# A decoder's attention on one core: each projection of a group of four batch elements in two halves, at two places of TensorE's slots

**Profile.** One profiled execution on the slowest core, in us unless ns is written; L12 is line 12 of the kernel. 1 busy time (PEld: TensorE's weight loads), 2 busy tenths in 40 slices (PEclk: granted clock), 3 DMA queues, 4 the chain that ended last, 5 costly groups with the idle time before them and its releaser, 6 DMA issues. The chain is left out here.

```text
span 2413.8 us, 73413 instructions
## 1 busy us (share of the span) xinstructions
PE 1826.5 (76%) x30382; PEld 1233.4 (51%) x30382; DVE 1377.6 (57%) x3155; ACT 1126.1 (47%) x1614; POOL 1147.7 (48%) x1049
## 2 busy tenths in 40 slices
PE   5888889999679756766666633899989999985364
PEld 2555566666467556444444421555555555544253
DVE  3777763645377694644455524777775444435753
ACT  2777765757324300433343411666666666651012
POOL 3454543444125401677777742677775333312015
PEclk9999985969559855888888865999999999995556
DMA  5444443434221101343333234333334343324113
GB/s 163 141 141 139 154 131 97 137 113 133 72 70 35 35 1 54 61 77 66 64 66 65 40 37 121 101 125 125 121 115 128 112 117 116 115 85 136 27 46 55
DMA packets 224079, 225.65 MB, mean 93 GB/s; under 512 B 60896, under 2 KB 170264, under 8 KB 223768
## 3 DMA queue, kind: packets, MB, share of 16 engines
q1 hardware_dynamic: 198424, 201.54, 27.6%
q0 software_dynamic: 25344, 19.62, 6.2%
HBM read 143.05 MB, written 78.42 MB: 92 GB/s over the span
## 5 line engine op out<-in xcount | busy, mean ns | idle before, releaser
L478 DVE TENSOR_REDUCE A_row_max<-A_ps_ring 128x8 bf16<-128x1024 f32 (+1 forms) x512 | 516.5, 1009 | 318.4 <-PE A_ps_ring L564 314.8
L379 ACT ACTIVATE A_probs<-A_ps_ring 128x1024 f32<-128x1024 f32 (+1 forms) x512 | 524.7, 1025 | 306.4 <-PE A_ps_ring L643 303.4
L661 PE MATMUL A_ps_o<-A_probs,A_v_ones 128*32 128x128 f32 (+1 forms) x8192 | 353.9, 294 | 16.9 <-POOL A_probs L366 15.2
L1564 POOL DMA_INDIRECT M_experts_rows<-table,M_index x144 | 161.4, 1121 | 258.2 <-issue 257.6
L1578 POOL DMA_INDIRECT acc<-M_experts_res,M_index x128 | 203.6, 1590 | 89.5 <-DVE M_experts_res L1675 51.6
L661 PEld LDWEIGHTS A_ps_o<-A_probs,A_v_ones 128*32 128x32 f32 (+1 forms) x8192 | 204.7, 114 | 78.6 <-POOL A_probs L366 18.0
L579 PE MATMUL A_ps_ring<-A_q_parts,A_k_parts 32*128 32x128 f16 x4096 | 216.6, 226 | 0.0
L643 PE MATMUL A_ps_ring<-A_max_rows,sel 32*128 32x128 bf16 x4096 | 212.9, 225 | 0.0
L564 PE MATMUL A_ps_ring<-A_k_parts,A_q_parts 32*128 32x128 f16 (+1 forms) x4096 | 192.2, 214 | 21.6 <-ACT A_probs L379 17.7
L1701 DVE TENSOR_TENSOR M_experts_hid<-M_experts_act_g,M_experts_ps_u 128x512 f32<-128x512 f32 x128 | 87.8, 686 | 206.0 <-ACT M_experts_act_g L1635 205.7
L1635 ACT ACTIVATE M_experts_act_g<-M_experts_ps_g 128x512 f32<-128x512 f32 x128 | 76.0, 595 | 255.6 <-PE M_experts_ps_u L1740 255.6
(11 more groups left out here) (231 smaller groups left out, 4119.9 us busy)
## 6 DMA issues: line engine op xcount, KB each, us to landing
A_q_parts<-parts_q SPq DMA_DIRECT2D x128, 256.0 KB, 3.2
parts_q<-A_q_both SPq DMA_DIRECT2D x64, 256.0 KB, 2.2
A_k_parts<-parts_k SPq DMA_DIRECT2D x64, 256.0 KB, 3.2
numerators<-A_raw SPq DMA_DIRECT2D x64, 256.0 KB
A_outT<-numerators SPq DMA_DIRECT2D x64, 256.0 KB, 3.2
A_outT<-reciprocals SPq DMA_DIRECT2D x64, 256.0 KB, 3.2
A_k_parts<-parts_k SPq DMA_DIRECT2D x64, 154.0 KB, 2.8
parts_k<-A_k_both SPq DMA_DIRECT2D x32, 256.0 KB, 2.9
```

Source lines behind the costliest of these rows:

```text
L379: nc.scalar.activation(probs[0:nk, n % 4, :], ring[0:nk, (2 * s) % 3].rearrange("p j n -> p (j n)"), ACT.Exp, scale=scale).then_inc(exp_do ...
L478: nc.vector.tensor_reduce(row_max[:, b % 2, 2 * half:2 * half + 2, 0:4], ring[:, (2 * s + 1) % 3, :, 0:4 * nk].rearrange("p j (g k) -> p j ...
L661: ins = mm(ps_o[32 * g:32 * g + VW, j * P:(j + 1) * P], v_ones[0:nk, q % 3, r, 4 * j + g, :], probs[0:nk, n % 4, (4 * jj + g) * P:(4 * jj ...
L1564: nc.gpsimd.indirect_dma_start(out=rows[:, q, t, :], out_offset=None, in_=table, in_offset=bass.IndirectOffsetOnAxis(ap=index[:, e, at:at ...
```

**Starting point.**

| | before |
|---|---|
| device time, median of 3 runs | 2425.88 us (2402.97 to 2428.09) |
| the profiled execution, its own time | 2415.54 us |
| its span | 2413.8 us |
| PE busy over the span | 1826.5 us (76%) |
| DVE, ACT, POOL busy over the span | 1377.6, 1126.1, 1147.7 us |
| PE busy in 40 to 300 us (A0), granted clock | 221.86 of 260 us, 1.00 |
| PE busy in 300 to 560 us (A1), granted clock | 244.35 of 260 us, 0.76 |
| PE busy in 1480 to 1740 us (A2), granted clock | 233.00 of 260 us, 0.93 |
| PE busy in 1780 to 2040 us (A3), granted clock | 239.73 of 260 us, 1.00 |

**Computes.**

```python
x = x + _L0_attn_ref(_layernorm(x), ...)                  # stage A0: biased, 128 keys
x = x + _L0_xattn_ref(_layernorm(x), ctx_1024, ctx_1024, ...)   # stage A1: biased, 77 keys
x = x + _L0_ffn_ref(_layernorm(x), ...)                   # stage M0
x = x + _L1_attn_ref(_layernorm(x), ...)                  # stage A2: rotary, causal, 128 keys
x = x + _L1_xattn_ref(_layernorm(x), ctx_1024, ...)       # stage A3: relative bias, 77 keys
x = x + _L1_ffn_ref(_layernorm(x), ...)                   # stage M1

def _L0_attn_ref(x, Wq, bq, Wk, bk, Wv, bv, Wo, bo):
    q = x @ Wq.T + bq
    k = x @ Wk.T + bk
    v = x @ Wv.T + bv
    ...
    scores = jnp.einsum('bhsd,bhtd->bhst', q, k) / jnp.sqrt(jnp.float32(HD))
    probs = jax.nn.softmax(scores, axis=-1)
    out = jnp.einsum('bhst,bhtd->bhsd', probs, v)
    ...
    return out @ Wo.T + bo
```

**Change tried.** The steps of a group are issued by a new function, at two places of each slot: place 0 behind the shift and ahead of the product with V, place 1 behind that product. Each step is cut into two halves (two of the four batch elements each, or half of the columns), and two tables say in which slot and at which place each half stands. In the plain stages (A0, A1, A3) T moves from slot 8 to 8 and 9, Q from 9 to 10, K from 11 to 11 and 12, V stays in 13 at both places, X moves from 39 to 38 and 39. In A2 (rotary) both halves stay where the step was. ScalarE's read-outs of T, Q and K move to slots 9, 10 and 12 in the plain stages. Only the first half waits and only the second signals.

```diff
+    PLAIN = {"T": ((8, 1), (9, 0)), "Q": ((10, 0), (10, 1)), "K": ((11, 1), (12, 0)), "V": ((13, 0), (13, 1)), "X": ((38, 1), (39, 0))}
+    ROPE = {"T": ((8, 1),) * 2, "Q": ((9, 1),) * 2, "K": ((11, 1),) * 2, "V": ((13, 1),) * 2, "X": ((39, 1),) * 2}
+
+    def halves_at(op, s, place):
+
+        found = []
+        for half in range(2):
+            for plan, rope in ((PLAIN, False), (ROPE, True)):
+                at, where = plan[op][half]
+                q = group_at(s, at)
+                if q is not None and where == place and of(q).rope == rope:
+                    found.append((q, half))
+        return found
...
-                    if (q := group_at(s, T_AT)) is not None:
+                    if (q := group_by_kind(s, 9, 8)) is not None:
...
-                    for at, which in ((Q_AT, 0), (K_AT, 1)):
+                    for at, which in ((10, 0), (12, 1)):
                         if (q := group_at(s, at)) is not None and not of(q).rope:
...
+                def group_steps(s, place):
+
+                    for q, half in halves_at("X", s, place):
+                        if half == 0:
+                            pe.wait_ge(outT_done, q + 1)
+                            pe.wait_ge(v_done, min(q + 4, ALL))
+                            if q >= 1:
+                                pe.wait_ge(x_done, q)
+                        for r in range(2 * half, 2 * half + 2):
+                            ins = mm(ps_a[:, r * D:(r + 1) * D], outT[:, q % 2, 0, r * P:(r + 1) * P], of(q).w["wo"][:],
+                                     start=True, stop=True)
+                        if half == 1:
+                            ins.then_inc(proj_made, 1)
...
+                    for q, half in halves_at("Q", s, place):
+                        if half == 0:
+                            pe.wait_ge(hT_done, q + 1)
+                        cols = slice(half * 2 * P, (half + 1) * 2 * P)
+                        ins = mm(ps_a[:, cols], of(q).w["wq"][:], hT[:, q % 2, cols], start=True, stop=True)
+                        if half == 1:
+                            ins.then_inc(q_made, 1)
...
                 for s in range(last + 1):
...
                         ins.then_inc(st_made, 1)
 
+                    group_steps(s, 0)
+
                     for n in pairs_at(s):
...
                         ins.then_inc(pv_made, 1)
 
-                    if (q := group_at(s, X_AT)) is not None:
...
-                    if (q := group_at(s, V_AT)) is not None:
...
+                    group_steps(s, 1)
```

More of the change, by code:

```diff
@@ L583, in scores_turned @@
                             yield
+                def group_steps(s, place):
[10 more added lines that the diff above has]
+                            ins.then_inc(proj_made, 1)
+                    for q, half in halves_at("T", s, place):
+                        if half == 0:
+                            if of(q).causal:
+                                pe.wait_ge(h_done_act, nth_causal(q))
+                            else:
+                                pe.wait_ge(h_done_pool, q + 1 - nth_causal(q))
+                            if q == 0 and biased_any:
+                                pe.wait_ge(both_done, 1)
+                            if q >= 1:
+                                pe.wait_ge(v_done, q)
+                            if q >= 4:
+                                pe.wait_ge(x_done, q - 3)
+                        for r in range(2 * half, 2 * half + 2):
+                            ins = nc.tensor.transpose(ps_a[:, r * P:(r + 1) * P], h[:, r, :], c.ident[:])
+                        if half == 1:
+                            ins.then_inc(hT_made, 1)
+                    for q, half in halves_at("Q", s, place):
+                        if half == 0:
+                            pe.wait_ge(hT_done, q + 1)
+                        cols = slice(half * 2 * P, (half + 1) * 2 * P)
+                        ins = mm(ps_a[:, cols], of(q).w["wq"][:], hT[:, q % 2, cols], start=True, stop=True)
+                        if half == 1:
+                            ins.then_inc(q_made, 1)
+                    if place == 1 and (q := group_at(s, Q_AT + 1)) is not None and of(q).rope:
+                        pe.wait_ge(q_turned, 2 * nth_rope(q) - 1)
+                        mm(ps_a[:], of(q).w["wq_rot"][:], hT[:, q % 2, :], start=True, stop=True).then_inc(q_rot_made, 1)
+                    for q, half in halves_at("K", s, place):
+                        cross, n = of(q).cross, GB * of(q).nk // 2
+                        if half == 0:
+                            if of(q).rope:
+                                pe.wait_ge(q_turned, 2 * nth_rope(q))
+                            else:
+                                pe.wait_ge(q_copied, nth_plain(q))
+                            if cross:
+                                pe.wait_ge(ctx_in[q % 2], 16 * sum(of(g).cross for g in range(q % 2, q + 1, 2)))
+                        cols = slice(half * n, (half + 1) * n)
+                        ins = mm(ps_a[:, cols], of(q).w["wk"][:], (cT if cross else hT)[:, q % 2, cols], start=True, stop=True)
+                        if half == 1:
+                            ins.then_inc(k_made, 1)
+                    if place == 1 and (q := group_at(s, K_AT + 1)) is not None and of(q).rope:
+                        pe.wait_ge(k_turned, 2 * nth_rope(q) - 1)
+                        mm(ps_a[:], of(q).w["wk_rot"][:], hT[:, q % 2, :], start=True, stop=True).then_inc(k_rot_made, 1)
+                    for q, half in halves_at("V", s, place):
+                        cross, nk = of(q).cross, of(q).nk
+                        if half == 0:
+                            if of(q).rope:
+                                pe.wait_ge(k_turned, 2 * nth_rope(q))
+                            else:
+                                pe.wait_ge(k_copied, nth_plain(q))
+                        src = cT[:, q % 2, :] if cross else hT[:, q % 2, :]
+                        for r in range(2 * half, 2 * half + 2):
+                            ins = mm(ps_a[0:nk, r * D:(r + 1) * D], src[:, r * nk:(r + 1) * nk], of(q).w["wv"][:],
+                                     start=True, stop=True)
+                        if half == 1:
+                            ins.then_inc(v_made, 1)
@@ L712, in _ @@
-                    if (q := group_at(s, K_AT + 1)) is not None and of(q).rope:
-                        pe.wait_ge(k_turned, 2 * nth_rope(q) - 1)
-                        mm(ps_a[:], of(q).w["wk_rot"][:], hT[:, q % 2, :], start=True, stop=True).then_inc(k_rot_made, 1)
-                    if (q := group_at(s, V_AT)) is not None:
[L718 to L728, removed]
+                    group_steps(s, 1)
```

**Forecast.** TensorE was taken as nearly the bound in the attention stages, losing short waits; 37 us gained from filled gaps less 24 us of stalls for outT gave a net 13 us, about 2412 us, range 2380 to 2448.

**Effect.** Change in run time: +3.1%.

| | before | after |
|---|---|---|
| device time, median | 2422.98 us (2402.97 to 2428.09, 4 runs) | 2517.28 us (2482.18 to 2549.74, 4 runs) |
| the profiled execution, its own time | 2415.54 us | 2530.39 us |
| its span | 2413.8 us | 2528.7 us |
| mean granted TensorE clock of the profiled execution | 0.829 | 0.780 |
| PE busy over the span | 1826.5 us (76%) | 1979.4 us (78%) |

The kernel is slower: the ratio is 1.0306, 95% interval 1.0178 to 1.0433, so whether it is slower by more than 2% stays open.

The account below looks back on a forecast made before the run.

Parts of the forecast that it names:

- the forecast's sum: Whole kernel: 37 us gained from filled gaps less 24 us of waits for outT, net gain 13 us.
- The gaps ahead of the turn of the row maxima would be filled: Attention stages, slots after one without a projection: halves recover 62% of 79.3 us, about 49; less a quarter for A2, 37.
- the waits of the forecast's sum: TensorE's short waits at slot heads for row maxima or the exponential: 45.0 + 17.7 + 16.6 = 79.3 us over the span.
- The change removes no work.: All the cut projections: work is not reduced, only spread from odd slots to even ones; no time given for it.
- X's first half would wait for outT: X a slot earlier leaves no slack: a stall of 0.5 us beyond the old gap in each of 48 groups, 24 us.
- ScalarE's read-outs would eat a little: Read-outs move into slots also holding an exponential and a copy of the result; a little lost, no size given.
- The strongest way to slower: Reciprocals a full slot late per group: 48 x 1.55 = 74 us against 37 gained, about 2463 us; slower by over 1%: 0.17.
- what TensorE loses in the attention stages are short waits: Attention stages: TensorE works some nine tenths of each stretch and loses short waits at slot heads, 79.3 us in all.
- the rivals: Ways to slower: the strongest was reciprocals a slot late in each group, about 2463 us; slower by over 1% had 0.17.

**Why the prediction was wrong.**

The forecast was 2412 us in a range of 2380 to 2448; the kernel took 2517.28 us by the median, 94 us more than the 2422.98 of before.

**The main cause is TensorE's granted clock, which the forecast's sum did not contain.** In stage A1 of the changed kernel the clock fell to 0.50 (1.2 GHz) and stayed there for 374 us with TensorE busy 99.8% of it; before, the two long low stretches of A1 lasted 72 and 48 us. The last thirteen groups of A1 took 338.9 us in the changed kernel and 257.1 before. A group of A1 takes 26.0 us at half clock and 16.8 us at full clock, and thirteen groups instead of five ran wholly at half clock: some 75 of the 115 us between the two profiled executions, an estimate from these times. In eight executions of the changed kernel the time goes with the clock, from 2457.58 us at a mean of 0.815 to 2549.74 at 0.772, about 21 us for each 0.01; carried on to the 0.829 of before this gives 2428 us, an estimate by which the change would have been nearly neutral without the clock.

**It is the separation of the halves that keeps the clock low.** With the halves standing together in the changed kernel's slots the kernel took 2412.52 us at a clock of 0.834, and in the old slots 2415.35 us at 0.831: neither the cut into more pieces nor the new slots cost anything. With Q alone together, and nothing else undone, 2450.84 us against 2523.1 for the changed kernel on the same chip. With Q of A1 made a second time, so with work added, 2444.51 us: in the profiled execution the clock still fell at 356 us and rose some 17 us later, right behind the long Q. On the chip of the run with Q alone together the kernel before took 2430.13 us; how much of the 21 us that remain there comes from the other cut steps, and how much from X's early demand, no run separates.

Falls happen in all of these kernels, some seen right behind a short stall of TensorE; what differs most is how soon the clock comes back (with Q alone together it also fell later, at 489 us). Where one step of a group alone was whole, all eight low stretches of 10 us or more that began and ended within A1 ended within 2 us behind that step: two behind X with X alone put back, two behind Q with Q alone together, four behind Q made again. In the two profiled executions of the changed kernel, with no whole step, the clock did not rise in A1 once it had fallen at 355 and 358 us. In the kernel before and in the two with all halves together a rise also stood behind a whole step, but there one is never far.

The Trainium skill, page "TensorE: Matmul & The Clock Gate", section "What's actually happening", says that a gate sets the clock by how busy the engine has recently been, and that idling is what brings the low level. The two levels, 0.50 and 1.00, agree, and falls right behind stalls of 0.70 and 1.13 us point the same way. But 374 us at 0.50 with the rows showing a busy share of 99.8% do not agree with that section's table, which puts a busy engine at full clock, and here the measurement decides: busy time in a trace is not by itself what lifts the clock.

Now the steps of the forecast, one by one.

- *The gaps ahead of the turn of the row maxima would be filled, 49 us for all stages, 37 without A2.* The gaps were filled: the waits of the forecast's sum fell from 79.3 to 36.2 us, a part of which is only that TensorE is hardly ever early at half clock. From 40 to 320 us, with a mean clock of 1.00 before and 0.97 after, those waits fell from 36.7 to 13.7 us, by 63% where the forecast had 62%. But other waits grew there, of V for the copy of K, of X for outT and of the scores for the ring, so all of TensorE's waits went down only from 39.8 to 27.4 us, and its busy time went up from 239.3 to 250.9 us, a part of that from the clock. The time did not follow, even at full clock: in A3, at 1.00 in both, a group took 20.4 us before and 20.4 us after; in A1 the one group of after wholly at full clock took 16.8 us, where those of before took 16.1 to 16.6.
- *"The change removes no work."* True, but it adds some: a separated half of Q holds TensorE for 0.53 to 0.63 us where half of a whole Q took 0.53, and the halves of T took more than half of the whole. In A3, in 240 us of each kernel at full clock, busy time rose from 226.6 to 232.5 us while the waits for the exponential shrank from 10.3 to 8.4. This term was missing. It hides when the halves stand together, where the kernel lost nothing.
- *X's first half would wait for outT, 0.5 us in each of 48 groups, 24 us.* Mis-sized: all waits of X for outT, the 10 us at the end of A1 that both kernels have among them, went from 22.0 to 24.4 us. Half clock hid a part of the term: with Q made again or Q together, X as early and A1 mostly at full clock, the same waits came to 33.3 and 32.3 us, 10 to 11 us more than before. Its real price was another: one such wait, of 1.13 us, stood ahead of the long fall of the clock, and one of 1.16 us in the second profiled execution of the changed kernel. With X alone put back there was no such wait in A0 and A1 up to 700 us, and the profiled execution still had the clock at 0.50 for some 80 us and again for over 130; over ten executions the median was 2443.8 us, at a mean clock of 0.826. So X has a share in it, as one of the steps that were cut or by its wait, but its early demand is not needed for the low clock.
- *ScalarE's read-outs would eat a little.* They did: V now waits for the copy of K, 5.0 us in 11 waits over the span.
- *The strongest way to slower, 2463 us by reciprocals a slot late,* had the right side and the wrong mechanism.

The step that failed is the first: that what TensorE loses in the attention stages are short waits, so that a wait filled is time gained. That sums waits and durations at one clock and puts the clock at nothing. The rows of before showed a mean clock of 0.76 in A1 against 1.00 in A0 and A3, and at half clock TensorE itself was the bound there (from 340 to 420 us it was busy for 77.87 of 80 us, at a mean of 0.55): the clock's share had to stand in the sum, and among the rivals. In its place the runs showed thirteen groups of A1 at half clock instead of five.

**What to carry to other kernels.**

Where a profile shows stretches at half clock, read what TensorE did when the clock fell and when it rose before moving its work, and put the clock beside the time of every run: an even schedule with fewer waits can cost more than one with gaps and long unbroken projections, as here 2517.28 us against 2422.98. Halves that fill gaps should be tried with a control in which they stand together. The Trainium skill, page "TensorE: Matmul & The Clock Gate", section "HAM oscillation — how this bites in real kernels", advises, for a matmul with few rows, to do all the K-tiles of one M-tile before waiting for a DMA, so that TensorE stays at the full clock. The run with Q put together, 72 us faster than the one with Q around the products with V, points the same way, but it is another case: what stood between the halves here was other matmuls and no wait.

**What the runs showed that was not expected.**

- Adding sixteen whole projections made the changed kernel 73 us faster (2444.51 against 2517.28 us).
- A schedule can lock into half clock: from 378 us on the groups of A1 followed each other at 26.04 us, to the hundredth in the rows read, and the clock did not rise until the stage was over.
- Left open: why the short falls ahead of the long one in the changed kernel (132 to 142 us, 314 to 320 us) were over in 10 and 6 us though its halves stand apart there too; why A3, whose steps are cut the same way, ran at 1.00 nearly throughout; how much of the mending with X put back comes from X in one piece and how much from the wait it no longer makes; and why a whole Q sometimes needs several groups to lift the clock.
